# Output projection and its residual ahead of the value projection in a six-layer transformer stage

## The diff under test

In TensorE's and GpSimd's order `SLOT`, Wo moves ahead of the values. In VectorE's order `DVE`, the residual with its statistics (Wo) moves ahead of the reading of the values. Nothing else changes: the same instructions, buffers and banks. GpSimd's work for the step Wo contains its copy from the values (`own_values`), between the power and the scaling, before and after.

```diff
--- before.py
+++ after.py
@@ -828,13 +828,13 @@
 
     NORMS, NORMED = [], 0
 
-    SLOT = ("turn S1 att project values Wo mapq A1 mapk h1 keys weights F1 sums S0 F2 nums A0").split()
+    SLOT = ("turn S1 att project Wo values mapq A1 mapk h1 keys weights F1 sums S0 F2 nums A0").split()
     LEAD = "turn project values mapq mapk keys sums S0 A0".split()
     FIRST = "turn S1 project values mapq A1 mapk keys weights sums S0 nums A0".split()
     TAIL = "S1 att Wo A1 h1 F1 F2 nums".split()
     END = "att Wo h1 F1 F2".split()
     ACT = "turn att project mapq A1 mapk h1 keys qz weights F1 A0".split()
-    DVE = "S1 values Wo Wo_norm keys weights F1 sums S0 F2 nums F2_norm".split()
+    DVE = "S1 Wo values Wo_norm keys weights F1 sums S0 F2 nums F2_norm".split()
     WITH = dict(Wo_norm="Wo", F2_norm="F2", qz="mapq")
     FILLS = dict(weights="", turn="w1", project="w0 w1", values="n1", mapq="s0 s1", mapk="s2 s3", keys="w0 w1", sums="w0",
                  S0="s0 s1 s2 s3", S1="s0 s1 s2 s3", A0="n0", A1="n1",
```

## The computation

```python
q, k, v = proj(Wq[l], bq[l]), proj(Wk[l], bk[l]), proj(Wv[l], bv[l])
Qp, Kp = _favor_phi(q, omega[l]), _favor_phi(k, omega[l])      # exp of a small projection
a = _causal_linear_attention(Qp, Kp, v)                        # masked scores and running sums
a = a.transpose(0, 2, 1, 3).reshape(bsz, slen, D_MODEL)
a = jnp.einsum('bsd,de->bse', a, Wo[l]) + bo[l]
h1 = _layer_norm(out + a, g1[l], be1[l])
y = jax.nn.relu(jnp.einsum('bsd,df->bsf', h1, W1[l]) + bf1[l])
y = jnp.einsum('bsf,fd->bsd', y, W2[l]) + bf2[l]
out = _layer_norm(h1 + y, g2[l], be2[l])
```

## Where the time went without the edit

| | before |
|---|---|
| median of 3 runs | 3309.5 us (3308.75 to 3312.98) |
| profiled execution: time, span of its trace | 3304.64 us, 3302.9 us |
| TensorE busy, whole span | 3079.8 us (93%) |
| VectorE / ScalarE / GpSimd busy | 2474.6 (75%) / 1947.6 (59%) / 1243.6 us (38%) |
| mean granted TensorE clock | 0.979 of full speed |
| stretch 1450 to 2880 us (transformer stage, almost whole): TensorE / VectorE / ScalarE / GpSimd busy | 1333.9 / 1148.2 / 805.3 / 533.1 of 1430 us |

### Its profile

How to read it: one execution, slowest core, us unless ns; L and a number is a source line. 1 busy time by engine, 2 the same in 40 slices (tenths; PEclk the granted TensorE clock), 3 DMA queues, 4 the chain that set the end, 5 groups by cost and what they waited for, 6 DMA issues and landing times. The chain is left out here.

```text
span 3302.9 us, 125213 instructions
## 1 busy us (share of the span) xinstructions
PE 3079.8 (93%) x53104; PEld 2306.0 (70%) x53104; DVE 2474.6 (75%) x6181; ACT 1947.6 (59%) x4062; POOL 1243.6 (38%) x1036
## 2 busy tenths in 40 slices
PE   7999999999999998899879999999999999957999
PEld 5777777777777776677656666666666666645877
DVE  6777776777776776777668888888888888747776
ACT  4666666666666665566455555556555555515665
POOL 4333333333333331555513333333333333334555
PEclk9999999999999998999989999999999999988999
DMA  3000100010100000333200000000000000002433
GB/s 115 28 33 31 36 29 33 28 36 28 36 28 33 30 30 18 114 113 112 91 18 3 3 19 3 19 3 3 19 3 19 3 3 3 3 1 93 123 123 100
DMA packets 75973, 129.36 MB, mean 39 GB/s; under 512 B 11424, under 2 KB 21152, under 8 KB 75040
## 3 DMA queue, kind: packets, MB, share of 16 engines
q1 hardware_dynamic: 75424, 121.36, 11.4%
HBM read 85.15 MB, written 2.62 MB: 27 GB/s over the span
## 5 line engine op out<-in xcount | busy, mean ns | idle before, releaser
L704 ACT ACTIVATE a_prob<-a_s,a_shift,a_scale 128x128 f32<-128x128 f32 (+3 forms) x512 | 311.9, 614 | 244.1 <-DVE a_shift L801 240.0
L1860 POOL TENSOR_TENSOR ffn_weighed<-ffn_silu,ffn_shares 128x512 f32<-128x512 f32 x256 | 333.8, 1307 | 246.5 <-ACT ffn_silu L1826 219.7
L798 DVE TENSOR_REDUCE a_neg_max<-a_s 128x2 f32<-128x256 f32 (+3 forms) x256 | 209.3, 818 | 264.3 <-PE a_s L603 264.3
L1032 POOL TENSOR_TENSOR t_rstd<-t_var_eps,minus_half 128x4 f32<-128x4 f32 x96 | 97.6, 1017 | 631.9 <-DVE t_var_eps L1421 629.5
L1336 ACT COPY t_num<-t_n 128x512 f32<-128x512 f32 x96 | 56.2, 586 | 405.6 <-PE t_n L1124 405.1
L1976 DVE TENSOR_TENSOR ffn_ps_u<-ffn_weighed,ffn_ps_u 128x512 f32<-128x512 f32 x256 | 177.2, 692 | 139.9 <-POOL ffn_weighed L1860 138.0
L1809 ACT CAST ffn_h_hi<-ffn_ps_u 128x512 fp32r<-128x512 f32 x272 | 159.6, 587 | 160.4 <-DVE ffn_ps_u L1976 155.8
L400 POOL CAST a_x_hi<-xT 128x512 fp32r<-128x512 f32 x65 | 39.6, 609 | 546.6 <-PE a_a L457 516.4
L1483 DVE TENSOR_TENSOR t_mixed<-t_s,upto 128x512 f32<-128x512 f32 x384 | 237.6, 679 | 7.2 <-PE t_s L1100 6.6
L692 ACT COPY a_probT<-a_t 128x128 f32<-128x128 f32 (+3 forms) x512 | 193.9, 435 | 66.3 <-PE a_t L618 65.0
L599 PE MATMUL a_s<-a_keys,a_query 64*128 64x128 f32 (+3 forms) x1024 | 209.4, 484 | 2.4 <-ACT a_prob L704 2.4
(11 more groups left out here) (233 smaller groups left out, 8923.4 us busy)
## 6 DMA issues: line engine op xcount, KB each, us to landing
ffn_shares<-ffn_spread SPq DMA_DIRECT2D x256, 256.0 KB, 3.2
a_k_swap<-a_k_own SPq DMA_DIRECT2D x128, 128.0 KB, 2.1
a_y_swap<-a_y_own SPq DMA_DIRECT2D x128, 128.0 KB, 2.0
staged<-in_pairs SPq DMA_DIRECT2D x8, 384.0 KB, 3.3
t_next<-in_t_w SPq DMA_DIRECT2D x12, 256.0 KB, 3.1
t_next_rows<-in_t_rows SPq DMA_DIRECT2D x6, 448.0 KB, 4.4
x<-in_x SPq DMA_DIRECT2D x8, 256.0 KB, 5.9
out<-x SPq DMA_DIRECT2D x8, 256.0 KB, 3.9
```

What stands on the lines that cost most here:

```text
L704: nc.scalar.activation(prob[c % 2][h][:, 0:(c + 1) * P], ps[f"s{h}"][:, 0:(c + 1) * P], ACT.Exp, bias=shift[:, k:k + 1], scale=scale[slot. ...
L798: nc.vector.tensor_reduce(neg_max[:, two], ps_s[:, :, 0:(c + 1) * P], AX.X, ALU.max, negate=True).then_inc(s["negs"], 1)
L1860: nc.gpsimd.tensor_tensor(weighed[n % 2][:], silu[n % 2][:], shares[k % RING][:], ALU.mult).then_inc(weighed_done, 1)
```

## On the chip

The edit cost 3.2% of the run time.

The changed kernel takes 3418.15 us (median of 4 runs, 3412.47 to 3422.35) where the kernel before takes 3311.24 us on the same chip: a ratio of 1.0315, 95% interval 1.0303 to 1.0328. It is 107 us slower. The forecast of 3392 us had the direction and the main mechanism, and was too low by 26 us; its upper bound of 3411 us was passed by 7 us.

The account below looks back on a forecast made before the run. TensorE, busy 1334 of 1430 us in the transformer stage, was taken to set the slot of about 26 us; 46 slots at 1.8 us net gave 83 us, so 3309.5 + 83 = about 3392 us, range 3358 to 3411.

Parts of the forecast that it names:

- upper bound of 3411 us: Transformer stage: a full 2.2 us TensorE stall in each slot gives 3411 us.
- A1 waits for the bank n1: TensorE ahead of A1: n1 is free at about 2237.3, A1 wanted 2235.08, so TensorE stalls 2.2 us.
- the residual starts no earlier: VectorE's residual: still waits for GpSimd's o_bias, which ends at 2233.82; 34.4 us in 34 waits, 1.0 us each.
- The rival that didn't come: VectorE's values under GpSimd's power: n1 free in time, h1 loses 0.7 us in 46 slots, 3277 us; chance of faster 0.04.
- the net cost of 1.8 us per slot: TensorE's slots: A1's stall less h1's give-back, 1.8 us in each of 46 slots, 83 us.
- The give-back: h1's wait for the normalised residual, given back: 22.6 us in 32 waits, 0.7 us each; 0.2 us in the slot shown.

## Looking back

### Why the forecast had the mechanism right and the size too small

In what follows, A1 is the step of 240 short matmuls and weight loads that fills PSUM bank n1 after VectorE has read the values out of it; mapq (four long matmuls) stands right ahead of it on TensorE, mapk (four more) right behind it, and then h1, which takes the normalised residual.

**What was asserted, and held: A1 waits for the bank n1.** The forecast said that VectorE would free n1 only after o_bias, the residual, its statistics and then the values, and that TensorE would stall about 2.2 us in one slot and some tenths less in others. In the changed kernel A1 starts 3.06 us after the residual in nearly every slot, against 1.05 us on average before, and the time from mapq to A1 grew by 91.7 us, 2.0 us in each of the 46 slots that have both the values and an output projection. This is the main cause of the loss of 107 us. Runs show it: with VectorE's new order alone the kernel took 3411.0 us against 3304.9 (ratio 1.033), with TensorE's new order alone 3307.1 us (1.0005), and with the values read right after the residual's addition, ahead of the statistics, 3330.8 us (1.008). What costs most is that VectorE works on 1.5 us of statistics before it reads a bank for which TensorE is waiting.

**What was asserted, and held: the residual starts no earlier.** It waits for GpSimd's o_bias, 55.5 us in 30 waits of a 1000 us stretch, 1.85 us each; before, 34.4 us in 34, 1.0 us each. The residual was moved into idle time that another engine ends, so it won nothing.

**The rival that didn't come.** Faster, 3277 us, if n1 came free in time. The values did hide under GpSimd's power (VectorE's wait for it fell from 1.13 to 0.5 us), but A1 was late in nearly every slot.

**The term that was mis-sized: the net cost of 1.8 us per slot.** It took A1 and mapk to last as long as before once they start, and gave no reason for it; the upper bound, 2.2 us in each slot, held the wait alone too. Measured, the net is 107.8 / 46 = 2.3 us. The missing part is 29 us inside A1 and mapk, in two pieces:

- Stops inside A1, 11 us. In eight slots A1 stops once for 1.55 to 1.93 us in its middle, and in a ninth for 0.97 us, 14.9 us in all. The timeline of one, weight loads left out:

```profile
2053.80 0.32 PE L1124 MATMUL t_n<-t_mixed,t_v_pad 128*32 128x64 f32 x8
2054.03 0.28 PE L1124 MATMUL t_n<-t_mixed,t_v_pad 128*32 128x64 f32 x2
...
2055.86 0.31 PE L1124 MATMUL t_n<-t_mixed,t_v_pad 128*32 128x64 f32 x6 [1.56 <-issue]
```

  In each of the eight, a 16,384 byte packet of the instruction queue starts 2.35 to 2.63 us before the matmuls go on, and ends 1.31 to 1.50 us before. An undisturbed A1 takes 1.81 us. The longest A1s of the kernel before, but for the one of the last slots without mapq, took 2.05 to 2.71 us; these eight take 3.6 to 4.0 us. All A1s with mapq that ran at full clock were together 6.6 us over 1.81 us each before; with the stop of the ninth they are 17.4 us over it in the changed kernel, 10.8 us more.

  The Trainium skill, "Runtime: NRT & Kernel Launch", section "Instruction fetch mechanics", says that an engine's code is refilled in blocks of 16 KiB, 256 instructions, by the sequencer while it works on the page before. The trace agrees on the size for TensorE: 428 packets, 7.01 MB, for its 109,585 instructions. A second instruction queue of this trace moves mostly packets of 8,192 bytes.

  As I read the stop, the sequencer, held at the wait right ahead of A1, can't run ahead of the matmuls while mapq's long ones execute, so the fetch comes too late to be hidden. The traces bear that out. Counted in blocks of 256 instructions, A1 starts at the same place of its block in the same slot before and after, and the stops stand at the same instruction of it (the 193rd or 194th) in all kernels; so the borders of the blocks didn't move, and the start of the packet did. In the changed kernel it starts 1.0 to 1.3 us after A1's first matmul in these nine slots, before in the same slots 0.1 to 0.6 us ahead of it. The other runs fall in line. With the values read ahead of the statistics, a wait of mostly 0.2 us right ahead of A1 was enough: 1.0 us after, 15.5 us of stops. With TensorE's new order alone, where A1 didn't wait: at most 0.4 us ahead, 5.6 us of stops. With A1 behind mapk: up to 0.3 us after, stops of 0.7 to 1.0 us, and in the one of these slots where A1 still waited for n1, 1.0 us after and a stop of 1.9 us. With the wait for n1 taken ahead of mapq: 1.0 to 2.3 us ahead, and no stop. The sequencer itself wasn't observed.

- The clock, 18 us: 11.5 us in A1 and 6.5 us in mapk (95.2 to 101.7 us). In nine slots A1 took 2.4 to 3.4 us without such a stop, and the ninth slot with a stop is the tenth at half clock; without that stop the ten A1s are 11.5 us over 1.81 us each. The stretch of one of them (busy us and instructions of TensorE, its weight loads, VectorE, ScalarE and GpSimd, then the granted clock, the DMA share and GB/s):

```profile
2168.30:2171.70 3.40, 3.40 (x121) 3.23 (x121) 1.38 (x4) 0.00 (x0) 2.26 (x4) 0.50 0.25 91
```

  The granted clock is 0.50, 1.2 GHz, right after TensorE was idle 3.39 us; in the nine slots it had been idle 2.1 to 3.6 us. The stalls of 0.9 to 2.1 us, all but one, left the clock at 2.4 GHz (granted 1.00). The kernel before has no stretch at half clock between 1935 and 2915 us, the changed one seven. The Trainium skill, "TensorE: Matmul & The Clock Gate", section "What's actually happening", has these two states, idle at 1.2 and busy at 2.4 GHz; the trace agrees, with 0.50 and 1.00 granted. No run changes the clock alone, so its share is read from the traces.

**The give-back was overrated.** The forecast took h1's wait for the normalised residual as 0.7 us per slot from a row of the weight loads (22.6 us in 32 waits), and didn't say how much of it the 1.8 us held. A weight load that idles while the matmuls before it run loses nothing. TensorE's own matmuls waited less in the same stretch, 1600 to 2600 us of the kernel before (total us, times, longest us):

```profile
PE t_n L1251 <- DVE t_xn L1428: 6.6, 5, 1.9
```

In the whole stage they waited 21.8 us, and half of that lies in the two last slots, which have no values. It fell to 10.5 us: 11 us given back, 0.25 us per slot.

**The sum as measured:** 91.7 (A1 late) + 10.8 (stops in A1) + 11.5 + 6.5 (clock) - 13.2 (h1's wait and what else shortened mapk to h1) + 0.5 (all other steps) = 107.8 us from the stage's first step to its last, beside 107 us in the timed runs.

### What to carry to other kernels

Before moving work ahead of the reading of a bank, ask who fills that bank next, and when it wants to start: the slack here was 2.2 us (from the end of the values, 1.0 us ahead of the residual, to A1, 1.2 us after its start), and the change put the values 3.9 us later. The residual won nothing, since its own start hung on a third engine. Count a stall of a dense engine with more than its length: here restarting cost another 29 us on 92, from stops during instruction fetches in code of many short instructions and from the halved clock. And take give-backs from the engine's own waits, not from the weight loads' beside it.

### What the runs showed of the hardware beyond what was expected

The same wait costs more where it is taken before long work instead of behind it. With TensorE's wait for n1 moved ahead of mapq, mapq no longer ran under it: TensorE idled 186.6 us in all instead of 88.4, usually 3.3 to 4 us a time, and the clock fell to 1.2 GHz in almost every slot: mapq's matmuls took 984 ns instead of 620, 65 us in all, on top of 98 us more idle time. A wait right ahead of short packed matmuls leaves another mark: in eight slots a packet of instructions that had started before A1 now started 1.0 to 1.3 us after its first matmul, and A1 took 1.8 to 2.2 us longer than its undisturbed 1.81 us.
